# A convolutional matrix factorisation: its reciprocal, the order of its halves, its third PSUM bank and its loops are changed

**Trace summary.** How to read it: one execution, slowest core, us unless ns; L and a number is a source line. 1 busy time by engine, 2 the same in 40 slices (tenths; PEclk the granted TensorE clock), 3 DMA queues, 4 the chain that set the end, 5 groups by cost and what they waited for, 6 DMA issues and landing times. The chain is left out here.

```text
span 7311.5 us, 237584 instructions
## 1 busy us (share of the span) xinstructions
PE 6411.8 (88%) x97977; PEld 3552.4 (49%) x97977; DVE 5529.1 (76%) x8000; ACT 4575.9 (63%) x6902; POOL 4757.4 (65%) x3220
## 2 busy tenths in 40 slices
PE   7999999999778888878888887888887888887787
PEld 3444444444345555545555554555554555554233
DVE  5666666666488888868888877888886888887898
ACT  3444444444257777757777766777775777776676
POOL 3333333333257888867788877788886888887576
PEclk9999999999899999999999999999999999999899
DMA  0000000000100000010000010000001000000221
GB/s 15 19 25 18 23 21 21 23 18 24 24 19 3 3 3 3 3 40 3 3 3 3 3 32 11 3 3 3 3 3 40 3 3 3 3 3 20 79 76 53
DMA packets 92373, 119.79 MB, mean 16 GB/s; under 512 B 23696, under 2 KB 73136, under 8 KB 91568
## 3 DMA queue, kind: packets, MB, share of 16 engines
q1 hardware_dynamic: 91568, 106.87, 4.9%
HBM read 53.67 MB, written 52.79 MB: 15 GB/s over the span
## 5 line engine op out<-in xcount | busy, mean ns | idle before, releaser
L190 POOL TENSOR_TENSOR nn_hf<-nn_hf,nn_sr 128x512 f32<-128x512 f32 (+1 forms) x800 | 1443.3, 1827 | 808.6 <-DVE nn_sr L380 808.6
L464 PE MATMUL nn_P<-nn_hh,nn_w 64*64 64x256 f16 x38400 | 1562.2, 278 | 318.5 <-issue 87.7
L464 PEld LDWEIGHTS nn_P<-nn_hh,nn_w 64*64 64x64 f16 x38400 | 977.6, 108 | 1003.2 <-issue 949.3
L385 DVE SCALAR_TENSOR_TENSOR nn_P<-nn_P,nn_xs 128x612 f32<-128x612 f32 x1200 | 962.3, 802 | 543.9 <-PE nn_P L464 534.6
L471 PE MATMUL nn_P<-nn_nh,nn_w 64*64 64x512 f16 x19200 | 1277.2, 379 | 73.9 <-DVE nn_hf L371 9.3
L258 ACT ACTIVATE nn_yy<-nn_P 128x612 f32<-128x612 f32 x1200 | 810.0, 675 | 787.7 <-DVE nn_P L385 783.1
L1168 PE MATMUL at_PC<-at_xp,at_w1T 97*128 97x512 f16 x5184 | 1235.8, 383 | 0.8 <-POOL at_xp L826 0.8
L391 DVE TENSOR_TENSOR nn_P<-nn_P,nn_nh 128x612 f32<-128x612 f32 x1200 | 958.5, 799 | 123.3 <-ACT nn_nh L262 116.1
L396 DVE SCALAR_TENSOR_TENSOR nn_nl<-nn_P,nn_yy 128x612 f16<-128x612 f32 x1200 | 952.6, 794 | 89.0 <-ACT nn_yy L265 57.3
L464 PE MATMUL nn_P<-nn_hl,nn_w 64*64 64x256 f16 x19200 | 987.4, 274 | 0.0
L276 ACT ACTIVATE nn_hh<-nn_hf 128x512 f16<-128x512 f32 (+1 forms) x780 | 650.8, 834 | 525.3 <-POOL nn_hf L190 525.0
(11 more groups left out here) (210 smaller groups left out, 7794.5 us busy)
## 6 DMA issues: line engine op xcount, KB each, us to landing
xn_scratch<-at_xb SPq DMA_DIRECT2D x128, 114.8 KB
nn_xs<-xn_scratch SPq DMA_DIRECT2D x48, 306.0 KB, 4.7
at_x<-in_x SPq DMA_DIRECT2D x32, 384.0 KB, 3.4
x_scratch<-at_x SPq DMA_DIRECT2D x64, 192.0 KB, 2.1
h_scratch<-nn_hf SPq DMA_DIRECT2D x48, 256.0 KB, 2.8
ml_xt<-x_scratch SPq DMA_DIRECT2D x32, 384.0 KB, 4.3
ml_ht<-h_scratch SPq DMA_DIRECT2D x128, 96.0 KB
out<-ml_ot SPq DMA_DIRECT2D x64, 192.0 KB, 2.1
```

The source lines that it names most:

```text
L190: e.tensor_tensor(hf[c][:, g, :], hf[c][:, g, :], sr[:, :].unsqueeze(1).broadcast_to((128, g.stop - g.start, A_COLS)), ALU.mult).then_inc( ...
L385: e.scalar_tensor_tensor(Pv[k % 2], Pv[k % 2], EPS * H_SCALE * W_SCALE, half(xs[u][:, k, :, :].rearrange("p i n -> p (i n)")), ALU.max, AL ...
L464: return pe.matmul(out[:, 0:AC, rows_y] if near else out[:, 1:BC, rows_y], w1[rows, wp, a, 1 if near else 0, k, cols], (hh, hl)[dp][u][row ...
```

**Starting point.**

| | us |
|---|---|
| median of 3 runs | 7317.52 (7316.42 to 7321.94) |
| span of the profiled execution | 7311.5 |
| the factorisation in it | some 4700, from 2040 to 6760 |
| busy over the whole span: PE / DVE / ACT / POOL | 6411.8 / 5529.1 / 4575.9 / 4757.4 |
| granted TensorE clock, mean | 0.971 of full speed |

**Reference program.**

```
h = full(1 / 96)
for 25 times:
    recon = conv2d(h, wt, groups=6)               # 3x3
    nu    = x / max(recon, EPS)
    h     = h * conv2d(nu, wp, groups=6)          # 3x3
    h     = h / max(h.sum(channels), EPS)
```

**Change tried.** It is in `nnmf` alone.
1. F(k), the second exponential, is gone, 1200 times. V(k) multiplies by the two-byte `nh` in place of `yy`, and no longer waits for ACT; L(k) no longer waits for V(k - 3).
2. Three halves of products are put between halves of another product: C45near, R1near, C45far, R1far; and C01near, drain, first part of C01far, R4near, second part of C01far, R4far. The drains of C45, R1 and R4 become waits on new semaphores (`recon_half`, `corr_half`), by which the near half was done before the other product's.
3. `P2` has three banks (`g % 3`) instead of two, so C waits for one or two fewer updates; `sr` is one per chunk.
4. The orders are new: on DVE W1 stands behind V0 and U4 (it stood ahead of X0), U5 behind W1. On POOL A1, B1, A2, B2, A3, A4, N3, B3, N1, N0, N2, B0. On ACT S3 stands between the clamp and the logarithm of the sum.
5. Pairs run through: the first slots of a pair overlap the last of the one before. `hf` is no longer set to 1/96: the first U is a multiplication by that number, and waits for the stores of H (`h_stored`). POOL sets `hh` and `hl` in place of the last B. x is loaded group by group.
6. Loops: three slots written out, one loop of three rounds with 50 slots in each, and 50 slots written out behind it. There is no inner loop.

PE at the beginning of a slot, before: R1 (256 columns), then C45 (512 columns); `x16` are folded rows, "waits" the semaphores. The drain in each is not a row of its own.

The diff, cut to its core:

```diff
-        def schedule(e, first_fn, slot_fn, last_fn, unroll=1):
-            with e.Fori(0, PAIRS) as j:
-                first_fn(e, j)
-                slot_fn(e, 0, SLOTS * j, 0, 0, j, 0)
-                slot_fn(e, 1, SLOTS * j + 1, (SLOTS - 1) * j + 1, 1, j, 0)
-                with e.Fori(0, (ITERS - 1) // unroll) as b:
-                    for r in range(1, unroll + 1):
-                        i = 2 * unroll * b + 2 * r
-                        slot_fn(e, 0, SLOTS * j + i, (SLOTS - 1) * j + i, 2, j, (SLOTS - 2) * j + i - 2)
-                        slot_fn(e, 1, SLOTS * j + i + 1, (SLOTS - 1) * j + i + 1, 2, j, (SLOTS - 2) * j + i - 1)
-                last_fn(e, SLOTS * j + SLOTS, j)
+        def schedule(e, step):
+            for b in range(BACK):
+                step(None, 0, b)
+            with e.Fori(0, PAIRS - 1) as t:
+                for b in range(BACK, SLOTS + BACK):
+                    step(t, 0, b)
+            for b in range(BACK, SLOTS + BACK):
+                step(None, PAIRS - 1, b)
+        def back(t, k, b, lag):
+            k, i = k + (b - lag) // SLOTS, (b - lag) % SLOTS
+            return (t, k, i) if t is not None or 0 <= k < PAIRS else None
...
+            def low(e, it, n):
+                c, g = chunk(it), UNIT[n]
+                if it[2] >= LAST:
+                    need(e, recon, count(it, 6, g.stop))
+                    e.sem_inc(pool_go, 1)
+                    start_h(e, c, n)
...
+            def step(t, k, b):
+                i0, i1, i2 = (back(t, k, b, lag) for lag in range(3))
+                add(pool, i0, 1); low(pool, i1, 1); add(pool, i0, 2); low(pool, i1, 2); add(pool, i0, 3); add(pool, i0, 4)
+                normalise(pool, i1, 3); low(pool, i1, 3); normalise(pool, i0, 1); normalise(pool, i0, 0); normalise(pool, i0, 2)
+                low(pool, i0, 0)
...
-            def nu_full(e, k, s):
-                e.activation(yy[k % RING][:, :], yy[k % RING][:, :], ACT.Exp, scale=-1.0).then_inc(inverted, 1)
...
+            def step(t, k, b):
+                i0, i1, i2 = (back(t, k, b, lag) for lag in range(3))
+                logarithm(act, i0, 0); nu_high(act, i0, 0); logarithm(act, i0, 1); nu_high(act, i0, 1); logarithm(act, i0, 2)
+                nu_high(act, i0, 2); clamp_sum(act, i1); split(act, i2, 3); log_sum(act, i1); exp_sum(act, i1); logarithm(act, i0, 3)
+                nu_high(act, i0, 3); logarithm(act, i0, 4); nu_high(act, i0, 4); split(act, i1, 0); logarithm(act, i0, 5)
+                nu_high(act, i0, 5); split(act, i1, 1); split(act, i1, 2)
...
+            def nu_low(e, it, k):
+                need(e, nu_back, count(it, 6, k + 1))
+                e.scalar_tensor_tensor(half(flat_nu(nl, k)), Pv[k % 2], 1.0, half(flat_nu(nh, k)),
+                                       ALU.subtract, ALU.mult, reverse0=True).then_inc(nu_lo, 1)
+            @only
+            def update(e, it, g):
+                c = chunk(it)
+                need(e, ratio, count(it, 6, 2 * (g // 2) + 2))
+                if it[2] < 2:
+                    if g == 0:
+                        need(e, h_stored[c], count(it, 0, 0, 16 * GROUPS))
+                    e.tensor_scalar(hf[c][:, g, :], P2[:, g % 3, :], H_SCALE / CH, None, ALU.mult).then_inc(h_raw, 1)
+                else:
+                    e.tensor_tensor(hf[c][:, g, :], P2[:, g % 3, :], hf[c][:, g, :], ALU.mult).then_inc(h_raw, 1)
...
+            def step(t, k, b):
+                i0, i1, i2 = (back(t, k, b, lag) for lag in range(3))
+                weigh(dve, i0, 0); update(dve, i1, 3); residual(dve, i0, 0); nu_low(dve, i0, 0); update(dve, i1, 4); weigh(dve, i0, 1)
+                update(dve, i1, 5); weigh(dve, i0, 2); residual(dve, i0, 1); nu_low(dve, i0, 1); residual(dve, i0, 2); nu_low(dve, i0, 2)
+                weigh(dve, i0, 3); sum_back(dve, i1); refine_sum(dve, i1); residual(dve, i0, 3); nu_low(dve, i0, 3); weigh(dve, i0, 4)
+                update(dve, i0, 0); update(dve, i0, 1); weigh(dve, i0, 5); residual(dve, i0, 4); nu_low(dve, i0, 4); residual(dve, i0, 5)
+                update(dve, i0, 2); nu_low(dve, i0, 5)
...
-                return pe.matmul(P2[cols, g % 2, :], w2[rows, wp, a, 1 if near else 0, g, cols], src[:, :, 0:AC, :] if near else src[:, :, 1:BC, :],
+                return pe.matmul(P2[cols, g % 3, :], w2[rows, wp, a, 1 if near else 0, g, cols], src[:, :, 0:AC, :] if near else src[:, :, 1:BC, :],
...
+            def recon_near(e, it, k):
+                u = chunk(it)
+                need(e, nu_lo, count(it, 6, k - 1))
+                for n, g in enumerate(UNIT):
+                    if g.start == k:
+                        need(e, h_lo[n], count(it, 1, 1))
+                e.sem_inc(pe_go, 1)
...
+                    mm = recon_mm(u, k, UPPER, UPPER, 1, a, wp, dp, (a, wp, dp) == (0, 0, 0))
+                mm.then_inc(recon_half, 1)
+            @only
+            def recon_far(e, it, k, settled):
+                u = chunk(it)
+                if settled:
+                    e.drain()
+                else:
+                    need(e, recon_half, count(it, 6, k + 1))
+                    e.sem_inc(pe_go, 1)
...
+            def corr_far(e, it, p, part, settled):
+                g = 2 * p
+                if part == 0:
+                    if settled:
+                        e.drain()
+                    else:
+                        need(e, corr_half, count(it, 3, p + 1))
+                        e.sem_inc(pe_go, 1)
+                for a, wp, dp in COMBOS[3 * part:3 * part + 3]:
...
+            def step(t, k, b):
+                i0, i1, i2 = (back(t, k, b, lag) for lag in range(3))
+                recon_near(pe, i0, 0); recon_far(pe, i0, 0, True); corr_near(pe, i1, 2, 0); corr_near(pe, i1, 2, 1); recon_near(pe, i0, 1)
+                corr_far(pe, i1, 2, 0, False); corr_far(pe, i1, 2, 1, False); recon_far(pe, i0, 1, False); recon_near(pe, i0, 2)
+                recon_far(pe, i0, 2, True); sum_up(pe, i1); recon_near(pe, i0, 3); recon_far(pe, i0, 3, True); corr_near(pe, i0, 0, 0)
+                corr_near(pe, i0, 0, 1); corr_far(pe, i0, 0, 0, True); recon_near(pe, i0, 4); corr_far(pe, i0, 0, 1, False)
+                recon_far(pe, i0, 4, False); recon_near(pe, i0, 5); recon_far(pe, i0, 5, True); corr_near(pe, i0, 1, 0)
+                corr_near(pe, i0, 1, 1); corr_far(pe, i0, 1, 0, True); corr_far(pe, i0, 1, 1, False)
```

359 lines of the change are left out of this document (121 added, 238 removed).

**Predicted.** A loop through POOL, SUM and the reciprocal was taken to set the 22.42 us slot. Slots of 21.20 gain 243 us over 199, edges 196: 7311.5 - 439 = 6872.5, plus 6.0, so 6880 us; range 6800 to 7030.

**Effect.** Change in run time: -6.2%.

| | before | after |
|---|---|---|
| median of 4 runs, us | 7318.92 (7316.42 to 7321.94) | 6867.11 (6863.22 to 6873.02) |
| span of the profiled execution, us | 7311.5 | 6861.5 |
| mean granted TensorE clock | 0.971 | 0.982 |
| first to last row of SUM's line, 199 slots, us | 4669.6 | 4219.4 |
| median slot, us | 22.43 | 21.09 |

The ratio after to before is 0.9382, with a 95% interval of 0.9369 to 0.9395: 6.2% faster. The forecast was 6880, 13 us above the median measured. All of the gain of 450 us in the span lies between the first and the last sum (4669.6 less 4219.4 is 450.2); attention and token MLP did not move.

A forecast was written before the change was run, and what follows sets the result against it.

The forecast's parts named there:

- The edges: Time outside the steady slot, at PE's jumps back and pair ends: 208 us falls to 12, a gain of 196 us.
- the pair's end: PE between two pairs: 34.3 us more than a slot, three times, 102.9 us in all, becomes 0.
- U0's wait for the stores: First update of a new pair, waiting for the stores of H: taken as 0, at most 12 us over six places.
- POOL's loop: Loop through POOL, SUM and the reciprocal: 22.42 less 2.31 (N3 behind A4) plus 0.96 (S3) gives 21.07 us.
- The chain through the banks: R(k+2) writes the PSUM bank V(k) reads: R3 starts 10.45 us after R0, the whole chain takes 21.06.
- The wait before R3: PE waits 1.3 us for V1 before R3, in place of the 1.48 us before SUM.
- the walk along PE up to R3: PE's own work from R0 through SUM, added up without waits: 9.11 us, so PE could start R3 then.
- The slot: Steady distance of two SUMs: 22.42 falls to 21.20 us, loops of 21.07 and 21.06 plus 0.13 for meshing.
- Interleaving: Rival, PE's alternating products: each switch costs a drain's 0.25 us, slot 21.95, 7030 us; chance 0.28.
- PE alone: Rival: only PE's own work of 19.47 us bounds the slot, giving 6535 us; chance 0.05.
- The slot did not stay: Rival that the slot stays: a longer wait before R3, only the edges gained, 7122 us; chance 0.08.
- Streaming: Slower rival: DVE, ACT and POOL stall fetching straight-line code, up to 3.4 us a slot, 7555 us; chance 0.06.

**Why the prediction was right, point by point.**

**The edges.** Predicted 208 to 12, gain 196; measured 208 to 22, gain 186. Three terms were off, and one was misread. The misread one is the pair's end: the prediction took 34.3 us three times from one of them, but the three distances are 56.73, 57.88 and 58.13, which is 105.5 over the slot and not 102.9. A jump costs 4.9 rather than 5.3 (97 us over 20). The two that are left cost more than the 6 each allowed: some 7 and 10 (8.2 and 11.8, less the 1.5 that a pair's end takes without one). Products at half their pace behind the stall (1.07 for 0.63 at 4229.24) are not the difference, since they follow a jump in the kernel before too. What is new in the rows is a further stall of "issue" two products into R0far (1.61 us at the first jump, 1.18 at the second) and C45 right behind R0, whose first 16 products take 2.12 us instead of 1.06 at the second jump. No run tells these two apart. And U0's wait for the stores, taken as 0, is 3.7 us over six places, inside its bound of 12. That a pair's end costs next to nothing else held: it is some 1.5 at each of three. No run left the pairs apart with the rest changed, so this part of the gain is read from the rows alone.

**POOL's loop.** Predicted 21.07. Measured in one slot: Z to N 0.77, to B0 4.91, B0 to A3 6.80, A3 to A4 1.26, A4 to SUM 1.43, SUM to the clamp 2.10, clamp to Z 3.69 (predicted 2.95 + 0.96), which is 20.96. Most terms held; S3 in the loop took 0.95 to the logarithm (2198.38 to 2199.33). That A4 and N3 changing places is the source of it stands by experiment (7442.09 without, 7223.87 with PE's clock kept up).

Two things in this part of the reading were weaker than they looked. First, that the hops add up to the slot is no evidence that they bind: in a steady state the distances of starts around any closed path do. They do in the kernel with the drains back too, where A4 to SUM takes 1.70 (median) and SUM waits for A4 in hardly any slot. What speaks for a hop is that the later step waits for the earlier one, or follows it with no idle time. Second, by that test the way over the clamp was only one of two. In the kernel before, Z also stood behind SUM by R3 and W3, as the run without the exponential shows. In the kernel after Z stands behind W3 as well: Q waits for ACT's exponential only three times.

```profile
DVE nn_sc L358 <- ACT nn_sy L268: 6.8, 3, 6.1
```

In the steady slot it follows W3 by 0.71, 0.09 us after the exponential's end (medians), where in kernels in which it does wait for ACT it starts 0.03 after it. So the way through ACT is some 0.06 us shorter than the slot, and the chain through the banks, which R3 hangs on by V1, passes its time to POOL's loop by W3. The two loops are as long as each other within 0.1 us, as predicted, but they are not separate.

POOL's idle time ahead of the normalises was to be 2 to 3 us; it is 0.64, with 1.52 ahead of B3. The sum, 2.16, is as predicted, and that B3 waits for S3 was left out.

**The chain through the banks.** Predicted 10.45 from R0 to R3; measured 10.36 (2208.80 to 2219.16). W1 was placed at 6.30 after R0, and is at 6.30. From R3 to R0 10.36 plus waits of 0.25 were predicted; it takes 10.59 (2198.21 to 2208.80).

**The wait before R3.** Predicted 1.3 us, measured 0.51. R3 comes when it was predicted; PE loses the other 0.8 us further up. C45near waits for V5, from R0far 0.99 where a far half takes 0.69, so 0.30; this wait the prediction overlooked (V5 at 2209.82, C45near 0.93 later). SUM comes 0.97 behind R2far, so it waits 0.29 for A4. And a half with a drain takes 0.96 to 0.97, not 0.92, so a drain costs 0.30, not 0.25. The waits over the whole run (us, times, longest):

```profile
PE nn_P L397 <- DVE nn_nl L341: 109.5, 200, 2.5
...
PEld nn_PS L473 <- POOL nn_acc L203: 75.7, 199, 2.6
```

The first row is R3 waiting for V1 in all but three cases, the second SUM waiting for A4 in 199 slots. The step that failed is the walk along PE up to R3, whose 9.11 us had no wait in it.

**The slot.** Both loops, 21.07 and 21.06 predicted, came out near 20.95, and a quarter of the slots take 20.96 or less; the median is 21.09 where 21.20 was taken. The allowance of 0.13 for two meshing loops was thus of the right size (0.14), but what makes up the 0.14 was not found. In time 0.11 us too much a slot is 22 us, and the edges' 10 us too little cancel half of it: 6880 for 6867. That they cancel is luck. That it binds is shown for POOL's loop: W1 ahead of U4 lengthens it, and W1 comes no later after R0 (6.10 us), and the slot grows. For the banks' chain the wait for V1 in 197 slots, and the drains' 0.66, speak; no run cut POOL's loop alone.

**The rivals.** Interleaving was worth 144 us, and R4near to R4far took 1.30 (1.34 without a switch, over 1.8 with one were the marks). PE alone (6535) would need both loops shorter. The slot did not stay. Streaming costs the small engines nothing inside a body, as their loops written out show (slots of 22.43 in both). The kernel after has 35 stalls of "issue" on PE in this stage, 20.8 us in all, of which one is the 4.59 and the others are 0.2 to 1.6.

The Trainium skill ("Runtime: NRT & Kernel Launch", Instruction fetch mechanics) calls the crossing of a block mostly hidden. The runs agree: slots of 22.43 with or without the other engines' stream, and stalls of some 0.3% of this stage on PE.

**Do the parts add up?** No. In the new kernel a part undone costs 184 (exponential), 144 (drains), 343 (bank) and 575 us (N3 first); the sum, 1246, is nearly three times the gain. In the old kernel three done alone make it slower, by 10 (no exponential), 735 (A4 first) and 488 us (A4 first with S3 moved). The new order is one package: A4's move needs S3's behind the clamp, that needs C01 between R3 and R4, and this the third bank and its half products. The two last links of that chain are read from the order and the rows; only the first two were run. The new loops and the pairs that run through are not in this sum.

**What to carry to other kernels.**

Follow the engine that is waited for until the path closes on itself, and add up that loop by distances of starts; where a change leaves two loops of equal length, neither an engine's busy share nor one of the waits tells the limit. Price a moved step at its new place: who waits for what it queues behind, and whether its inputs are there yet (A4 for U4, R4 for B3). Judge the parts of a reordering together, since one alone can lose 10% while all together gain 6%. And a loop whose hops add up to the period is not yet a bound: look at each hop for a wait, or for two instructions with no gap between them.

**What the runs showed of the hardware that was not expected.**

- Idle time of TensorE ahead of a sum can cost more than itself. In the kernel before, products kept their pace behind up to 1.5 us of it, in every steady slot; without the exponential, behind 1.60 to 1.66 us, the granted clock fell in 11 of 74 cases; with N3 first, behind 1.8 to 2.6 us, it fell in most slots, and filling that time with products nobody needs made the kernel 218 us faster.
- A jump back out of a body of eight slots shows as 4.0 to 4.4 us of "issue" on PE, is followed by products at half their pace, and costs 4.9 us. Out of the body of 50 slots, with all engines jumping, it cost some 7 and 10.
- POOL's jump back out of a body of 48 slots showed as 10.0 to 10.5 us of "issue", where its loop of two slots showed none.
- Four engines that fetch a straight line of 48 slots run their slots as fast as with loops two slots long; the program of 203 slots written out is the quickest.
